# Expert rounds of a gated LSTM tower: from a loop that loads at its steps to rounds written out, with loads issued during a first layer

**Profile.** How to read it: one execution, slowest core, us unless ns; L and a number is a source line. 1 busy time by engine, 2 the same in 40 slices (tenths; PEclk the granted TensorE clock), 3 DMA queues, 4 the chain that set the end, 5 groups by cost and what they waited for, 6 DMA issues and landing times. The chain is left out here.

```text
span 14431.2 us, 1227869 instructions
## 1 busy us (share of the span) xinstructions
PE 13334.1 (92%) x551472; PEld 9529.9 (66%) x551472; DVE 9440.2 (65%) x38430; ACT 6742.3 (47%) x26036; POOL 943.4 (7%) x4275
## 2 busy tenths in 40 slices
PE   7898699899898996999999999999999999999966
PEld 5566422322223224999999999999999999999932
DVE  4895597694893974666666666666666666666611
ACT  3223277284582771444444444444444444444411
POOL 0000000000000000111111111111111111111100
PEclk9999899999998998999999999999999999999988
DMA  0000000201102002000000000000000000000011
GB/s 4 17 19 5 18 7 11 70 2 55 25 2 68 13 11 76 10 12 10 12 10 9 10 10 12 10 12 10 11 8 10 12 10 12 10 12 8 6 37 38
DMA packets 248348, 253.38 MB, mean 18 GB/s; under 512 B 59856, under 2 KB 224192, under 8 KB 239808
## 3 DMA queue, kind: packets, MB, share of 16 engines
q1 hardware_dynamic: 235168, 218.51, 5.3%
q10 hardware_dynamic: 6144, 12.60, 0.6%
q0 software_dynamic: 6688, 17.84, 0.5%
HBM read 137.11 MB, written 84.97 MB: 15 GB/s over the span
## 5 line engine op out<-in xcount | busy, mean ns | idle before, releaser
L1465 PE MATMUL banks<-l_wh,l_state 128*16 128x128 f16 x524288 | 7985.2, 219 | 95.6 <-DVE l_state L1535 15.7
L1465 PEld LDWEIGHTS banks<-l_wh,l_state 128*16 128x16 f16 x524288 | 7309.1, 90 | 771.8 <-DVE l_state L1535 625.4
L1486 ACT ACTIVATE l_gates<-l_z 128x24 f32<-128x24 f32 x4096 | 913.2, 223 | 4083.7 <-DVE l_z L1524 4065.0
L1045 DVE TENSOR_REDUCE r_best<-banks 128x2 f32<-128x1024 f32 x2048 | 2398.3, 1217 | 50.8 <-PE banks L1038 28.5
L1258 ACT ACTIVATE t_probs<-banks 128x512 f32<-128x512 f32 x4096 | 2121.7, 603 | 398.4 <-PE banks L1209 392.6
L1535 DVE TENSOR_TENSOR l_state<-l_opened,l_squashed 128x16 f16<-128x16 f32 x4096 | 952.3, 232 | 1126.8 <-ACT l_squashed L1496 1126.8
L1529 DVE TENSOR_TENSOR l_kept<-l_gates,l_cell 128x8 f32<-128x8 f32 x4096 | 686.1, 168 | 1219.7 <-ACT l_gates L1486 1219.3
L1209 PE MATMUL banks<-g_qs,g_ks 49*128 49x512 f16 x4096 | 1251.1, 393 | 51.6 <-ACT t_probs L1258 34.6
L1522 DVE STREAM_TRANSPOSE l_turned<-banks 128x128 f32<-128x128 f32 x4096 | 1278.4, 312 | 15.2 <-PE banks L1465 15.2
L1568 POOL COPY l_past<-l_h 128x8 f32 x4096 | 809.4, 198 | 7208.7 <-DVE l_state L1540 7208.7
L1491 ACT ACTIVATE l_opened<-l_gates,l_held 128x8 f32<-128x8 f32 x4096 | 1231.3, 301 | 0.0
(11 more groups left out here) (262 smaller groups left out, 7858.0 us busy)
## 6 DMA issues: line engine op xcount, KB each, us to landing
projections<-p_stage SPq DMA_DIRECT2D x128, 512.0 KB, 3.2
l_xin<-projections SPq DMA_DIRECT2D x1024, 64.0 KB
g_qs<-r_turned SPq DMA_DIRECT2D x1024, 0.2 KB
hidden_states<-l_past POOLq DMA_DIRECT2D x128, 128.0 KB, 3.3
b_past<-hidden_states SPq DMA_DIRECT2D x16, 1024.0 KB
m_weights<-in_L_ffn_w SPq DMA_DIRECT2D x192, 64.0 KB, 1.8
g_qs<-f_oT SPq DMA_DIRECT2D x96, 64.0 KB, 2.8
g_ks<-f_oT SPq DMA_DIRECT2D x96, 64.0 KB, 3.5
```

The costliest lines, as they stand in the source:

```text
L1045: return c.nc.vector.tensor_reduce(self.best[:, unit % 2, 2 * m:2 * m + 2], c.psum[:, 4 + 2 * (m % 2):6 + 2 * (m % 2), :], AX, ALU.max)
L1465: last = nc.tensor.matmul(c.psum[32 * j:32 * j + ROWS * HALVES, d, 0:COLS], state[:, d, kind, at:at + ROWS * HALVES], wh[:, part, d, e, k, ...
L1486: nc.scalar.activation(gates[:, d, 0:3 * UNITS], z[:, d, 0:3 * UNITS], ACT.Sigmoid, scale=1 / PRODUCT).then_inc(sems["gated"][d], 1)
```

**Starting point.**

- median of 3 runs: 14434.32 us (14426.45 to 14454.19)
- the profiled execution's own time: 14432.84 us
- its span: 14431.2 us
- TensorE busy in the span: 13334.1 us (92%)
- LSTM loop ends (last `l_state` on VectorE): at 13720.8 us
- first instruction of the last part's rounds (SP, L266): at 13729.16 us
- last addition to the residual (L1627) ends: at 14424.55 us
- granted TensorE clock over the span: 0.961 of full speed

**Task.**

```python
gate_s = sigmoid(relu(mem @ sw1 + sb1) @ sw2 + sb2)
gate_t = tanh(relu(mem @ tw1 + tb1) @ tw2 + tb2)
g = gate_s * gate_t
return _ln(relu(g @ dw1 + db1) @ dw2 + db2, dg, dbeta)
...
w = softmax(x @ router_w + router_b)
return einsum('ebsd,bse->bsd', outs, w)
```

**Modification.**

`expert_back`, called from a hardware loop, becomes `expert_backs`, called once; the four rounds are written out one behind the other with e a constant. There are two tiles `b_past`, used in turn, and each gate and the decoder has weight and bias tiles of its own. The first round's `loads` are the 8 transfers as before. The first layer of "sig" takes as `later` the 4 transfers of "tan", the 6 of the decoder and, except in the last round, the 4 hidden states of the next expert. The first layer of "tan" takes as `later` the 4 transfers of the next expert's "sig". The layers have no other loads. `dense_features` is unchanged.

```diff
@@ -1585,47 +1585,61 @@
                     pool.wait_ge(past_out[q], rounds * 64)
 
 
-def expert_back(c, a, e, hist, router, unscale):
+def expert_backs(c, a, hist, router, unscale):
 
     nc = c.nc
     with ExitStack() as mem:
-        past = c.sb(mem, "b_past", [P, 2, KT, T])
+        pasts = [c.sb(mem, "b_past", [P, 2, KT, T]) for _ in range(2)]
         hid, gate, other = (c.sb(mem, n, [P, KT, T]) for n in ("b_hid", "b_gate", "b_other"))
-        w1, w2 = c.sb(mem, "b_w1", [P, 2 * KT, W]), c.sb(mem, "b_w2", [P, KT, W])
-        b1, b2 = c.sb(mem, "b_b1", [P, KT]), c.sb(mem, "b_b2", [P, KT])
+        w1, w2, b1, b2 = ({}, {}, {}, {})
+        for kind in ("sig", "tan"):
+            w1[kind], w2[kind] = c.sb(mem, "b_w1", [P, 2 * KT, W]), c.sb(mem, "b_w2", [P, KT, W])
+            b1[kind], b2[kind] = c.sb(mem, "b_b1", [P, KT]), c.sb(mem, "b_b2", [P, KT])
+        wh, bh = c.sb(mem, "b_wh", [P, KT, W]), c.sb(mem, "b_bh", [P, KT])
         wd, rows = c.sb(mem, "b_wd", [P, KT, D]), c.sb(mem, "b_rows", [P, 3, D])
-
-        def layer(src, w, kt, out, func, b, loads, scale=1.0):
+        y = other[:, 0, :].rearrange("p (i d) -> p i d", d=D)
+
+        def hidden_states(e):
+            return [(pasts[e % 2][:, d, k, :], hist[e, d, k, :, :]) for d in range(2) for k in range(KT)]
+
+        def gate_weights(kind, e):
+            return [(w1[kind][:, :, :], a[kind + "_w1"][e]), (b1[kind][:, :], a[kind + "_b1"][e]),
+                    (w2[kind][:, :, :], a[kind + "_w2"][e]), (b2[kind][:, :], a[kind + "_b2"][e])]
+
+        def decoder_weights(e):
+            return ([(wh[:, :, :], a["dec_w1"][e]), (bh[:, :], a["dec_b1"][e]), (wd[:, :, :], a["dec_w2"][e])]
+                    + [(rows[:, j, :], wide(a[n][e])) for j, n in enumerate(("dec_b2", "dec_g", "dec_beta"))])
+
+        def layer(src, w, kt, out, func, b, loads=(), later=(), scale=1.0):
             dense_features(c, lambda k, n: src(k)[:, n * BLK:(n + 1) * BLK], lambda k, m: w[:, k, m * P:(m + 1) * P], kt, KT,
                            lambda m, n: out[:, m, n * BLK:(n + 1) * BLK], func, bias=lambda m: b[:, m:m + 1], loads=loads,
-                           scale=scale)
-
-        first = [(past[:, d, k, :], hist[e, d, k, :, :]) for d in range(2) for k in range(KT)]
-        for kind, func, out in (("sig", ACT.Sigmoid, gate), ("tan", ACT.Tanh, other)):
-            layer(lambda k: past[:, k // KT, k % KT, :], w1, 2 * KT, hid, ACT.Relu, b1,
-                  first + [(w1[:, :, :], a[kind + "_w1"][e]), (b1[:, :], a[kind + "_b1"][e]),
-                           (w2[:, :, :], a[kind + "_w2"][e]), (b2[:, :], a[kind + "_b2"][e])],
-                  scale=unscale[:, :])
-            layer(lambda k: hid[:, k, :], w2, KT, out, func, b2, [])
-            first = []
-        with nc.Block() as block:
-            @block.vector
-            def _(dve):
-                nc.vector.tensor_tensor(gate[:, :, :], gate[:, :, :], other[:, :, :], ALU.mult)
-        layer(lambda k: gate[:, k, :], w2, KT, hid, ACT.Relu, b1,
-              [(w2[:, :, :], a["dec_w1"][e]), (b1[:, :], a["dec_b1"][e]), (wd[:, :, :], a["dec_w2"][e])]
-              + [(rows[:, j, :], wide(a[n][e])) for j, n in enumerate(("dec_b2", "dec_g", "dec_beta"))])
-        y = other[:, 0, :].rearrange("p (i d) -> p i d", d=D)
-        dense_tokens(c, lambda k, i: hid[:, k, i * P:(i + 1) * P], lambda k, n: wd[:, k, :], KT, [D],
-                     lambda i, n: y[:, i, :], plus=lambda i, n: rows[:, 0, :])
-        normalize(c, y, y, TILES, D, gamma=rows[:, 1, :], beta=rows[:, 2, :])
-        with nc.Block() as block:
-            @block.vector
-            def _(dve):
-                step = Chain(dve, c.stepped)
-                step(nc.vector.tensor_tensor(y, y, router[:, :, bass.ds(e, 1)].to_broadcast([P, TILES, D]), ALU.mult))
-                step(nc.vector.tensor_tensor(c.x[:, :, :], c.x[:, :, :], y, ALU.add))
-        c.clear()
+                           scale=scale, later=later)
+
+        for e in range(EXPERTS):
+            past = pasts[e % 2]
+            more = e + 1 < EXPERTS
+            layer(lambda k: past[:, k // KT, k % KT, :], w1["sig"], 2 * KT, hid, ACT.Relu, b1["sig"],
+                  loads=hidden_states(e) + gate_weights("sig", e) if e == 0 else [],
+                  later=gate_weights("tan", e) + decoder_weights(e) + (hidden_states(e + 1) if more else []), scale=unscale[:, :])
+            layer(lambda k: hid[:, k, :], w2["sig"], KT, gate, ACT.Sigmoid, b2["sig"])
+            layer(lambda k: past[:, k // KT, k % KT, :], w1["tan"], 2 * KT, hid, ACT.Relu, b1["tan"],
+                  later=gate_weights("sig", e + 1) if more else [], scale=unscale[:, :])
+            layer(lambda k: hid[:, k, :], w2["tan"], KT, other, ACT.Tanh, b2["tan"])
+            with nc.Block() as block:
+                @block.vector
+                def _(dve):
+                    nc.vector.tensor_tensor(gate[:, :, :], gate[:, :, :], other[:, :, :], ALU.mult)
+            layer(lambda k: gate[:, k, :], wh, KT, hid, ACT.Relu, bh)
+            dense_tokens(c, lambda k, i: hid[:, k, i * P:(i + 1) * P], lambda k, n: wd[:, k, :], KT, [D],
+                         lambda i, n: y[:, i, :], plus=lambda i, n: rows[:, 0, :])
+            normalize(c, y, y, TILES, D, gamma=rows[:, 1, :], beta=rows[:, 2, :])
+            with nc.Block() as block:
+                @block.vector
+                def _(dve):
+                    step = Chain(dve, c.stepped)
+                    step(nc.vector.tensor_tensor(y, y, router[:, :, e:e + 1].to_broadcast([P, TILES, D]), ALU.mult))
+                    step(nc.vector.tensor_tensor(c.x[:, :, :], c.x[:, :, :], y, ALU.add))
+            c.clear()
 
 
 def layer1_experts(c, a, zx, hist):
@@ -1667,8 +1681,7 @@
             with nc.Fori(0, EXPERTS) as e:
                 expert_front(c, a, e, xT, zx)
         lstms(c, a, zx, hist, unscale)
-        with nc.Fori(0, EXPERTS) as e:
-            expert_back(c, a, e, hist, router, unscale)
+        expert_backs(c, a, hist, router, unscale)
 
 
 def program(nc, a):
```

**Forecast.** In the edited 696 us it took the gaps between serial, barrier-ended blocks as the bound. Terms 44.8 + 18.4 + 6.9 + 25.3 - 1 = 94.4 us off 14432.84 gave 14338.4, as median 14340; range 14318 to 14366, its own 14320 to 14362.

**After the run.** Faster: a run takes 0.73% less time than it did.

The changed kernel takes 14318.76 us (median of 4 runs, 14313.89 to 14327.28) against 14430.39 for the kernel before in the same comparison: ratio 0.9927, 95% interval 0.9914 to 0.9941, so 0.6% to 0.9% faster. The profiled execution took 14313.89 us, with a span of 14312.3.

A forecast was written before the change was run, and what follows sets the result against it.

The forecast's parts named there:

- Boundaries: Into rounds two to four, TensorE's wait for loads shrinks to a bare block change: 14.9 us saved each, 44.8 in all.
- "tan"'s gap: Before "tan"'s first layer, the gap falls from 5.47 to 0.86 us: 4.6 saved four times, 18.4 in all.
- "tan"'s clock: "Tan"'s first layer, after a shorter gap, keeps full clock: 27.7 us instead of 29.47, 6.9 us saved in all.
- decoder: Between the gates' multiplication and the decoder's matmul, 6.84 us becomes 0.4: 6.3 saved four times, 25.3 in all.
- The cost of the moved transfers: Beside "sig"'s first layer, 5.57 MB need 16.2, 19.5 or 19 us by three estimates, within 29.5: cost nothing.
- cold layers: Decoder's layer and "sig"'s first layer start at the lower clock after long gaps and stay at 15.8 and 29.5 us.
- The code term: Rounds two to four, written out, must fetch their instructions: at most about 0.3 us a round, 1 us lost in all.
- Transfers that outlast the layer: Rival: beside "sig"'s first layer, transfers need 37 us against 29.5, 7.5 lost in three rounds; 14363 us, chance 0.05.
- Loads of round one sharing the engines: Rival: round one's first matmul waits for up to 10.6 MB, up to 16 us more; up to 14356 us, chance 0.06.
- Code fetch at every block: Rival: in rounds two to four, 17 blocks and clears each wait 1.5 us, 76 us lost; 14416 us, chance 0.05.
- A dearer way back of the LSTM loop: Rival: each of 1024 loop returns costs 0.55 us instead of 0.06, 500 us more; 14840 us, chance 0.02.
- "Tan"'s weights waited for again: Rival: uncovered wait at the block's end loses 18.4 + 6.9 us; 14365, chance counted under "Transfers that outlast the layer".

The follow-up runs named there:

- each half alone: Rounds written out, with only hidden states and "sig" weights early, or only "tan" and decoder weights early; ratios to the kernel before 0.9975 and 0.9965.
- kept busy: The changed kernel plus useless matmuls beside the gates' product, normalize and router steps; edited part 572.89 us, ratio to the kernel before 0.9928.

**Why the prediction was right, and where it missed.**

**The terms.** Boundaries 44.8 forecast, 44.65 found; "tan"'s gap 18.4 and 18.66; "tan"'s clock 6.9 and 6.89; decoder 25.3 and 25.73. The sum of 94.4 stands against 92.6. The experiment with each half alone ties the first to the early states and the other three to the early weights. The cost of the moved transfers, put at nothing with 10 us of cover, is nothing: they end 20.8 us into a layer of 30.7. That is a little more than the dearest of the three figures of the prediction (16.2, 19.5 and 19), and leaves the cover of 10 us.

**The step that failed** is the cold layers. The prediction said "the decoder's layer stays at 15.8 instead of 14, and "sig"'s first layer ... at 29.5". Before, these layers took 15.73 to 15.88 and 29.48 to 29.59 us, so alike that I took the excess for a constant. After they took 15.66 to 16.95 and 29.31 to 30.73: 3.4 us against the gain. The run that was kept busy shows that the excess is the clock's. But in the second trace of the changed kernel the same layers took 15.36 to 15.64 and 29.54 to 30.06 us, 0.4 us against the gain, and the edited part saved 95.5 us, 1.1 more than forecast. So what failed is that a cold layer's time was held to be a constant; how large its part in the change is, these two traces leave between 0.4 and 3.4 us. Why it differs from round to round isn't shown by these runs, nor whether the kernel before is always as even as in its one trace.

**The code term**, 1 us against the gain, did not exist: writing out made the gaps 3.4 us shorter, by the loop's way back, which was inside the forecast of the boundaries, and by 1.9 us at "tan" and the decoder, which was not, and which no longer counted once the transfers were hidden. The reading of round one left out two packets of a second instruction queue, `q14`, that came before its first matmul (the earlier trace rows shows `q8` alone); it changes nothing in the term.

**The time itself** came out 21 us below 14340. Of that nothing is the edited part's, which gained 1.8 us less than forecast. The range allowed the median 14 us either way from the spread of three runs; over 27 runs the kernel before spans 72 us, and of the 33 us between the two traces of the changed kernel 30 lie ahead of the LSTM loop. The forecast range, 14318 to 14366, held the first median (14318.76) by less than 1 us and the second (14328.61) well. The first is luck: the terms named for the forecast's own range, 14 us and eleven times 0.2, lead down to about 14324 and not to 14320, and the rivals, which lower the edge to 14318, are all dearer and can lower nothing.

**The signs.** One sign of being wrong did show: the LSTM loop ended 26 us earlier than in the kernel before, where the prediction had set 15. It says nothing of the mechanism, since the same program ended it at 13730.81 in its other trace, 10 us later than before; the bound was too tight for what executions differ by. The rounds took 147.1 to 147.7 us from matmul to matmul and not "about 150", but the prediction's own terms give 146.8. No instruction packet came with a longer gap: the gaps of the four rounds agree within 0.1 us.

**The rivals.** Transfers that outlast the layer: not here; they would from about 10 MB. Loads of round one sharing the engines: 0.3 us in one queue, 4.4 us in two. Code fetch at every block: none that shows. A dearer way back of the LSTM loop: from its first to its last `l_turned` the loop took 8068.3 and 8074.4 us in the two traces of the changed kernel and 8067.9 in the only one of the kernel before, nothing near the 94 us that would eat the gain. "Tan"'s weights waited for again: they landed inside "sig"'s first block, whose end no transfer set.

**What to carry to other kernels.**

In a chain of barrier-ended blocks, price a prefetch by the time from the end of the last real work to the next start, less what a bare block change costs; here that gave the three gaps' terms to within half a microsecond each. Before prefetching, look at what else lies in the same gap: the transfers were 15 of 40 us, and VectorE's part of it, moved beside the next layer, brought 79 us more in the edited part, after 93 for the whole change. Compare edits that are worth less than the executions' own spread by a fixed stretch of the trace, not by the total.

**What the runs showed that was not expected.**

- A gap of 2.31 us let TensorE's clock fall in three cases of four (15.6 us for the layer), one of 2.44 us did not (13.97). Behind gaps up to 1.8 us none fell. The length of the gap alone does not decide in that stretch.
- The same layer behind the same gap of 6.31 us takes from 15.36 to 16.99 us.
- Two executions of one program differ by 30 us at the start of the LSTM loop, while the loop itself, 8068 to 8075 us, and the rounds, within 3 us, hardly do.
- Large transfers run at 422 GB/s beside float32 matmuls and at 423 without them, and the matmuls are not slower beside 201 GB/s (27.70 us for the layer, as with none).
